# Two buffers for the convolved tile and a second pair of banks ahead of a state-space loop

**Profiler page.** How to read it: one execution, slowest core, us unless ns; L and a number is a source line. 1 busy time by engine, 2 the same in 40 slices (tenths; PEclk the granted TensorE clock), 3 DMA queues, 4 the chain that set the end, 5 groups by cost and what they waited for, 6 DMA issues and landing times. The chain is left out here.

```text
span 3576.5 us, 50214 instructions
## 1 busy us (share of the span) xinstructions
PE 2952.2 (83%) x16336; PEld 2312.9 (65%) x16336; DVE 2157.2 (60%) x3738; ACT 1590.6 (44%) x3214; POOL 1436.8 (40%) x1294
## 2 busy tenths in 40 slices
PE   5899998999998279923599999999999828888898
PEld 4666676676676279922477777777777615555787
DVE  5655655556655257635488888888888582222232
ACT  2434444434433034402367777777777512222221
POOL 2644655555544300030166666666666521111000
PEclk9999999999999589956699999999999958888999
DMA  1000000000000232221133333233232200000000
GB/s 72 1 1 1 16 1 2 15 1 1 7 1 1 107 127 98 88 79 41 59 106 107 96 106 114 86 113 111 92 107 95 92 33 1 6 6 6 0 0 24
DMA packets 122608, 180.64 MB, mean 51 GB/s; under 512 B 11108, under 2 KB 95076, under 8 KB 119528
## 3 DMA queue, kind: packets, MB, share of 16 engines
q1 hardware_dynamic: 119272, 168.99, 14.3%
q0 software_dynamic: 3072, 8.39, 0.7%
HBM read 155.33 MB, written 22.02 MB: 50 GB/s over the span
## 5 line engine op out<-in xcount | busy, mean ns | idle before, releaser
L653 POOL TENSOR_TENSOR attn_probs<-attn_probs,attn_rinv 128x1024 f32<-128x1024 f32 (+6 forms) x256 | 355.7, 1396 | 345.4 <-DVE attn_rinv L503 336.2
L581 ACT ACTIVATE attn_probs<-attn_score,attn_nmax 128x1024 f32<-128x1024 f32 (+6 forms) x256 | 213.5, 834 | 241.9 <-DVE attn_nmax L498 239.7
L388 PE MATMUL attn_bank<-attn_pT,attn_V 128*128 128x512 f32 (+3 forms) x832 | 318.7, 535 | 0.9 <-ACT attn_pT L458 0.9
L645 POOL TENSOR_TENSOR attn_rs<-attn_raw,attn_rope 64x512 f32<-64x512 f32 x160 | 238.7, 1492 | 196.8 <-ACT attn_raw L558 190.5
L407 PE MATMUL attn_score<-attn_kT,attn_qT 128*128 128x512 f32 (+3 forms) x1248 | 308.5, 377 | 6.5 <-ACT attn_probs L581 6.5
L1723 ACT ACTIVATE ssm_decay<-ssm_decay,ssm_tab 128x128 f32<-128x128 f32 x1024 | 312.5, 393 | 0.0
L1782 DVE SCALAR_TENSOR_TENSOR ssm_cv<-ssm_xbank,mamba_conv,ssm_cv 128x1021 f32<-128x1021 f32 (+2 forms) x192 | 245.5, 1279 | 92.3 <-ACT ssm_cv L1698 92.0
L417 PE MATMUL attn_tbank<-main_ident,attn_probs 128*128 128x128 f32 x1376 | 202.7, 280 | 76.5 <-DVE attn_pT L456 58.8
L388 PEld LDWEIGHTS attn_bank<-attn_pT,attn_V 128*128 128x128 f32 x832 | 160.1, 197 | 151.2 <-issue 131.0
L1640 PE MATMUL ssm_ybank<-ssm_wout,ssm_yg 128*128 128x256 f32 x1024 | 245.9, 384 | 3.9 <-issue 3.9
L407 PEld LDWEIGHTS attn_score<-attn_kT,attn_qT 128*128 128x128 f32 x1248 | 217.4, 191 | 42.0 <-issue 6.1
(11 more groups left out here) (271 smaller groups left out, 6449.3 us busy)
## 6 DMA issues: line engine op xcount, KB each, us to landing
ssm_decay<-sums_rows SPq DMA_DIRECT2D x128, 512.0 KB, 3.7
ssm_eacb<-decay_rows SPq DMA_DIRECT2D x224, 128.0 KB, 3.1
ffn_w_in<-moe_w_dram SPq DMA_DIRECT2D x16, 1024.0 KB, 6.1
moe_in<-disp_zeros SPq DMA_DIRECT2D x4, 1280.0 KB, 8.5
ffn_rows<-moe_in SPq DMA_DIRECT2D x8, 640.0 KB, 7.2
moe_out<-ffn_result SPq DMA_DIRECT2D x8, 640.0 KB, 6.5
ssm_wx_in<-ssm_wx_dram SPq DMA_DIRECT2D x8, 512.0 KB, 5.4
ssm_wg_in<-ssm_wg_dram SPq DMA_DIRECT2D x8, 512.0 KB, 4.7
```

What stands on the lines that cost most here:

```text
L388: last = nc.tensor.matmul(out[:, q0:], V[b][:, j, :], pT[c][:, j, q0:], start=(j == 0), stop=(j == nb - 1))
L581: nc.scalar.activation(probs[u % NP][:, 0:keys_of(i)], score[u % 2][:, 0:keys_of(i)], ACT.Exp, bias=nmax[:, u % NP:u % NP + 1], scale=1.0, ...
L645: nc.gpsimd.tensor_tensor(rs[i][lo:lo + DH // 2, :], raw[i][half, :], rope[half, table, c * BANK:(c + 1) * BANK], ALU.mult).then_inc(sin_d ...
L653: nc.gpsimd.tensor_tensor(row, row, rinv[:, u % NP:u % NP + 1].broadcast_to([P, keys_of(i)]), ALU.mult)\
```

**Old kernel.**

- time, median of 3 runs: 3579.52 us (3578.13 to 3589.37)
- profiled execution: own time, span: 3578.34 us, 3576.5 us
- TensorE matmul busy: 2952.2 us (83%)
- VectorE busy: 2157.2 us (60%)
- ScalarE busy: 1590.6 us (44%)
- GpSimd busy: 1436.8 us (40%)
- 2100 to 2300 us, inside the loop: TensorE, VectorE, ScalarE busy: 185.85, 175.36, 145.84 us

**Task.**

```python
x = hBC.transpose(0, 2, 1)                     # channels x tokens
x = conv_general_dilated(x, conv_w, (1,), [(K_ - 1, 0)], ...)   # K_ = 4 taps, one filter per channel
hBC = silu((x + conv_b[None, :, None]).transpose(0, 2, 1))
...
xh = hs.reshape(b, s, H_, P_); D_res = D[:, None] * xh; xh = xh * dt[..., None]
...                                            # state-space products, chunk by chunk
y = (Y_diag + Y_off).reshape(b, s, H_, P_) + D_res
yg = y.reshape(b, s, INTER) * silu(gate)
return (norm_w * (yg * rsqrt(mean(yg * yg) + EPS))) @ out_proj_w.T
```

**Modification.**

`cv` becomes a pair, used in turn by a tile's number. The two accumulators of the in-chunk product, `dbank0` and `dbank1`, become halves of one tile `dbanks`, at the same place and use as before in the loop; in the first five tiles, the even ones are projected into `dbanks` and the odd ones into `xbank`. The waits follow: `tap_now` waits for the `finish_x` of two tiles before, `project_x` of the first tiles for the taps of two tiles before, and `tanh_x` now waits for the `finish_x` of the tile before, as `th` is still one. Ahead of the loop the order becomes: the next tile's taps before the tile's own `finish_x`, and the fifth projection before the two gate projections.

```diff
--- before.py
+++ after.py
@@ -1399,7 +1399,7 @@
         wout = pair("wout", [P, GC, D])
         nw, skip = mem.sb("nw", [P, XC]), mem.sb("skip", [P, XC])
         tab = pair("tab", [P, 4, NT * GH])
-        cv, th = mem.sb("cv", [P, S]), mem.sb("th", [P, S])
+        cv, th = pair("cv", [P, S]), mem.sb("th", [P, S])
         xct = pair("xct", [P, GC, S])
         gate = pair("gate", [P, GC, GB])
         xn = mem.sb("xn", [P, GH, SP_])
@@ -1409,9 +1409,9 @@
         yg = pair("yg", [P, GC, P])
         sq, tmp = mem.sb("sq", [P, GC, P]), mem.sb("tmp", [P, 2, P])
         state, scaled = mem.sb("state", [P, BANK]), mem.sb("scaled", [P, BANK])
-        xbank = mem.ps("xbank", [P, S])
+        xbank, dbanks = mem.ps("xbank", [P, S]), mem.ps("dbanks", [P, S])
         gbank, tbank, sbank, ybank = (mem.ps(n, [P, BANK]) for n in ("gbank", "tbank", "sbank", "ybank"))
-        dbank = [mem.ps(f"dbank{i}", [P, BANK]) for i in range(2)]
+        dbank = [dbanks[:, i * BANK:(i + 1) * BANK] for i in range(2)]
         names = ("consts_in wx_arrived wg_arrived wxh_done wxl_done wgh_done wgl_done skip_ready xp_done tap_done inner "
                  "conv_done tanh_done xc_done gp_done gtanh_done gate_done tx_done xn_copied xdt_done xw_done relu_done ex_done "
                  "m_done off_done t1_done diag_done t3_done yg_done sq_done half_done fold_done sr_done acc_set st_done sd_done "
@@ -1464,6 +1464,10 @@
                 r = r % (HALVES * GC)
                 self.s, self.q = r // GC, r % GC
                 self.m = self.g * (HALVES * GC) + r
+
+                self.early = isinstance(self.m, int) and self.m <= GC
+                self.bank = dbanks if self.early and r % 2 == 0 else xbank
+                self.cv = cv[r % 2]
 
             def weight(self, t):
                 return conv[:, bass.ds(self.g * GC + self.q, 1), t:t + 1].rearrange("p a t -> p (a t)")
@@ -1575,12 +1579,12 @@
             def _(pe):
                 def project_x(k):
                     pe.wait_ge(wxl_done, k.g * GC + k.q + 1)
-                    wait(pe, conv_done, k.m)
+                    wait(pe, conv_done, k.m - 1 if isinstance(k.m, int) and k.m <= GC + 1 else k.m)
                     for c in range(S // BANK):
                         t0 = k.s * S + c * BANK
                         todo = [(w, x, d) for d in range(DK) for w, x in split_products((wx, xT))]
                         for n, (w, x, d) in enumerate(todo):
-                            last = nc.tensor.matmul(xbank[:, c * BANK:(c + 1) * BANK], w[:, k.q, d, :], x[:, d, t0:t0 + BANK],
+                            last = nc.tensor.matmul(k.bank[:, c * BANK:(c + 1) * BANK], w[:, k.q, d, :], x[:, d, t0:t0 + BANK],
                                                     start=(n == 0), stop=(n == len(todo) - 1))
                     last.then_inc(xp_done, 1)
 
@@ -1622,7 +1626,7 @@
                         pe.wait_ge(t1_done, k.links)
                     for h in range(GH):
                         c, f = h // 2, h % 2
-                        last = nc.tensor.matmul(dbank[k.j][f * SP_:(f + 1) * SP_, c * P:(c + 1) * P], xdt[k.j][:, h, :], mT[:, h, :],
+                        last = nc.tensor.matmul(dbanks[f * SP_:(f + 1) * SP_, k.j * BANK + c * P:k.j * BANK + (c + 1) * P], xdt[k.j][:, h, :], mT[:, h, :],
                                                 start=k.first and c == 0, stop=True, skip_group_check=True)
                     last.then_inc(diag_done, 1)
 
@@ -1666,11 +1670,10 @@
                             if exists(fresh.m, CONVS):
                                 project_x(fresh)
 
-                for r in range(GC):
+                for r in range(GC + 1):
                     project_x(Conv(0, r))
                 project_gate(Step(0, 0, 0))
                 project_gate(Step(0, 0, 1))
-                project_x(Conv(0, GC))
                 x_to_rows(Step(0, 0, 0))
                 x_to_rows(Step(0, 0, 1))
                 project_x(Conv(0, GC + 1))
@@ -1693,14 +1696,15 @@
 
                 def tap_now(k):
                     act.wait_ge(xp_done, k.m + 1)
-                    wait(act, xc_done, k.m)
+                    wait(act, xc_done, k.m - 1)
                     act.sem_inc(absorbed_act, 1)
-                    nc.scalar.activation(cv[:, :], xbank[:, :], ACT.Identity, bias=k.weight(CK),
+                    nc.scalar.activation(k.cv[:, :], k.bank[:, :], ACT.Identity, bias=k.weight(CK),
                                          scale=k.weight(HALO)).then_inc(tap_done, 1)
 
                 def tanh_x(k):
                     act.wait_ge(conv_done, k.m + 1)
-                    nc.scalar.activation(th[:, :], cv[:, :], ACT.Tanh, scale=0.5).then_inc(tanh_done, 1)
+                    wait(act, xc_done, k.m)
+                    nc.scalar.activation(th[:, :], k.cv[:, :], ACT.Tanh, scale=0.5).then_inc(tanh_done, 1)
 
                 def tanh_gate(k):
                     act.wait_ge(gp_done, k.n + 1)
@@ -1756,12 +1760,12 @@
                     round_wx(0, q)
                 for j in range(2):
                     round_wg(0, j)
+                tap_now(Conv(0, 0))
                 for r in range(GC):
-                    tap_now(Conv(0, r))
+                    tap_now(Conv(0, r + 1))
                     tanh_x(Conv(0, r))
                 tanh_gate(Step(0, 0, 0))
                 tanh_gate(Step(0, 0, 1))
-                tap_now(Conv(0, GC))
                 tanh_x(Conv(0, GC))
                 exps(Step(0, 0, 0))
                 copy_x(Step(0, 0, 0))
@@ -1779,7 +1783,7 @@
                     else:
                         dve.wait_ge(tap_done, k.m + 1)
                     lag = HALO - t
-                    ins = v.scalar_tensor_tensor(cv[:, lag:], xbank[:, 0:S - lag], k.weight(t), cv[:, lag:], ALU.mult, ALU.add)
+                    ins = v.scalar_tensor_tensor(k.cv[:, lag:], k.bank[:, 0:S - lag], k.weight(t), k.cv[:, lag:], ALU.mult, ALU.add)
                     if t < HALO - 1:
                         ins.then_inc(inner, 1)
                     else:
@@ -1789,7 +1793,7 @@
                     dve.wait_ge(tanh_done, k.m + 1)
                     wait(dve, tx_done, (k.g * HALVES + k.s - 1) * HC)
                     wait(dve, t3_done, (k.g * HALVES + k.s - 1) * HC)
-                    v.scalar_tensor_tensor(xct[k.s][:, k.q, :], th[:, :], 1.0, cv[:, :], ALU.add, ALU.mult).then_inc(xc_done, 1)
+                    v.scalar_tensor_tensor(xct[k.s][:, k.q, :], th[:, :], 1.0, k.cv[:, :], ALU.add, ALU.mult).then_inc(xc_done, 1)
 
                 def finish_gate(k):
                     dve.wait_ge(gtanh_done, k.n + 1)
@@ -1876,14 +1880,14 @@
                 dve.wait_ge(consts_in, 32)
                 v.tensor_scalar(skip[:, :], skip[:, :], 0.5, None, ALU.mult).then_inc(skip_ready, 1)
                 dve.wait_ge(skip_ready, 1)
+                for t in range(HALO):
+                    tap(Conv(0, 0), t)
                 for r in range(GC):
                     for t in range(HALO):
-                        tap(Conv(0, r), t)
+                        tap(Conv(0, r + 1), t)
                     finish_x(Conv(0, r))
                 finish_gate(Step(0, 0, 0))
                 finish_gate(Step(0, 0, 1))
-                for t in range(HALO):
-                    tap(Conv(0, GC), t)
                 finish_x(Conv(0, GC))
                 scale_wout(0, 0)
                 decays(Step(0, 0, 0))
```

**After the run.** The changed kernel takes 3495.74 us (median of 4 runs, 3486.3 to 3501.8) against 3578.82 (3577.4 to 3589.37).

A forecast was written before the change was run, and what follows sets the result against it. The prediction took TensorE, 94% busy, as the real limit, idling for the state that VectorE delivers late. It summed 16 us ahead of the loop and 43 in it to 59 us, giving 3521 us, range 3503 to 3548.

The forecast's parts named there:

- Ahead of the loop: 16 us forecast: Five convolutions before the loop: two pairs of banks cut each period from 10.7 to 6.5 us, four times 4.2, about 16 us.
- In the loop: 43 us forecast: State-space loop: ScalarE's tap no longer waits for the closing product; 80% of TensorE's 54 us idle for the state, 43 us.
- In odd steps it runs close behind TensorE: Odd loop steps: VectorE follows TensorE closely, so only 80% of the 54 us wait was taken, 43 us.
- The way to slower, 109 us: Loop: three taps and mask product stretch 0.47 us each, 109 us against 59 gained, about 3629 us; slower given 0.02.
- VectorE's two waits, 1.9 us per round: Loop, 800 us: VectorE waited 53.3 us for ScalarE's tap and 34.9 for the exponentials, 1.9 us per pair of steps.

**Why the forecast had the mechanism and missed the size.**

A round below is the two steps of the loop in which one tile is made; the loop is taken from ScalarE's tap of the sixth tile to that of the last one, 58 rounds. The main cause of the outcome: with one buffer, ScalarE's tap of a tile waited for VectorE's closing product of the tile before, and the exponentials queued behind that tap; VectorE's product of the exponentials with the mask and the new state came after them, and TensorE stood still for the state. The second buffer takes the closing product out of this chain. With the buffer alone the loop went from 984.2 to 912.5 us and the kernel to 0.9795 of its time; TensorE's weight loads waited 9.7 us for the state where it had been 73.8. The second pair of banks and the order ahead of the loop give the rest: with the old wait put back in the loop the kernel took 0.9941 of the time before.

**Ahead of the loop: 16 us forecast, 19.4 measured.** The step said that the fills drop out of the round and leave ScalarE's tap, three taps and the closing product, 6.5 us where it was 10.7. The third, fourth and fifth tap of ScalarE now follow one another by 6.4 us, and the first four before followed by 10.4 to 11.0, so the step holds for the round. Its sum does not follow the five tiles: four times 4.2 are 16.8, and from the first to the fifth tap 23.8 us are won (46.9 before, 23.1 after). The second tap now waits only for its own fill and comes 3.1 us after the first, where it was 11.0, and the fifth tile, which before came behind both gate projections (its tap 14.9 us after the fourth's), now goes ahead of them. Of this 4.4 us are given back between the fifth tap and the sixth (16.0 us before, 20.4 after). That 16 came near 19.4 is in part luck.

**In the loop: 43 us forecast, 70.3 measured. This is the step that failed, and it failed in its size.** It said that TensorE is the limit and idles for the late state, took that idle time from the rows of TensorE's products (26.2 and 14.4 us in 800, scaled to 54), and then 80% of it. The limit was named rightly; the row understated the wait. From tap to tap the products' rows show 50.4 us of wait before and 3.2 after, the weight loads' rows 73.8 and 9.6. The loads' 64 us match all but 6 of the 70.3. A product's row is counted from the modelled end of the product before, which lies behind the start of the next one when nothing waits: with the wait gone, the product with the state starts at 2226.62 while the transposes are shown until 2226.19 + 0.60 = 2226.79. So a wait shows shorter there, or not at all: one wait of the kernel before has 0.85 us in the products' row and 1.09 in the loads', and from tap to tap the products' rows have 56 waits, the loads' 97, with 23.4 us more, 0.24 per wait. Two other kernels fit. With ScalarE's tap cut short in the kernel before, the loop won 47.8 us, and the loads' wait fell by 44.1, the products' by 40.7; with VectorE's second tap cut short it won 21.2, and they fell by 13.8 and 6.3. The loads' row for the 800 us read beforehand had 43.0 + 16.8 = 59.8 us, which scaled the same way gives 79. The share was set too low as well: 64 of 74 is 87%, not 80, and of the products' rows themselves 47 of 50.4 went, 94%.

**"In odd steps it runs close behind TensorE."** That holds. With about 0.9 us of products per round left out of the changed kernel, only 0.26 us per round were won, and TensorE waited 50.6 us for the state again. After the change TensorE's own work binds, with hardly any slack behind it.

**The way to slower, 109 us by VectorE's operations stretching beside those of others.** It did not come. VectorE's busy time in the loop is 866.9 us before and 871.0 after, and the closing product's median 1.685 and 1.687 us.

**What the forecast had not sorted out** is which part of VectorE's path comes late. It summed VectorE's two waits, 1.9 us per round, as if they were worth the same. In the kernel before, with 1.0 us of VectorE's first tap cut away in each round, the time was the same (0.9995); with 0.8 us of ScalarE's tap cut away it was 0.9877. The wait for the exponentials ended last, and VectorE's first tap stood in its shadow.

The Trainium skill, "Perfetto Trace Analysis", section "Optimization Strategy", advises to look for the gaps on the engine being optimized, to find the semaphore that ends each and what updates it, and so to start or finish those dependencies sooner. This case's trace agrees: TensorE's wait for the state, followed back, led to ScalarE's tap, and with the tap free the loop took 71.7 us less. On TensorE the gap has two rows here, 73.8 us in the loads' and 50.4 in the products', and the larger one is nearer the price.

**What to carry to other kernels.**

Where TensorE is nearly saturated and waits for one late tile, the weight loads' idle time is the better estimate of what removing the wait gives: here it gave 64 us of 70, against 47 by the products' rows, and in two kernels with one operation cut short 44 of 48 and 14 of 21, against 41 and 6. Follow such a wait back through every engine's queue, not only through the data: here the exponentials did not need the convolved tile at all; they stood behind an instruction that waited for its buffer. To learn whether an operation lies in the chain, cut it short and time the kernel: of two operations in the same step, 1.0 us cut from one was worth nothing and 0.8 us cut from the other was worth all of it.

**What was not expected of the hardware.**

The closing product, with two operands in SBUF, and GpSimd's products hold each other up, in either direction. In one place of the changed kernel VectorE begins first and GpSimd's product, 1.04 us in most places, takes 2.03; in another GpSimd began first, and VectorE's takes 1.69 where it took 1.22:

```profile
1997.38 1.22 DVE L1796 SCALAR_TENSOR_TENSOR ssm_xct<-ssm_th,ssm_cv 128x1024 f32<-128x1024 f32 x1
1997.47 2.03 POOL L1923 TENSOR_TENSOR ssm_scaled<-ssm_state,ssm_tab 128x512 f32<-128x512 f32 x1
```

```profile
2218.18 1.04 POOL L1923 TENSOR_TENSOR ssm_scaled<-ssm_state,ssm_tab 128x512 f32<-128x512 f32 x1
```

The closing product beside the second began at 2218.62 and took 1.69 us. There 2218.18 + 1.04 = 2219.22, and from there VectorE's own length would end at 2220.44, where it ended at 2220.31; in the first, 1997.38 + 1.22 = 1998.60, and 0.9 us later GpSimd was done. The Trainium skill, "SBUF — State Buffer", section "Who interferes with whom", has this as an exclusive lock: a VectorE instruction with two inputs in SBUF contends with a GpSimd instruction that reads SBUF, and the order of issue decides who is blocked. These rows agree.

TensorE's granted clock ahead of the loop followed how densely it worked. In the kernel before, 5.4 to 5.5 us of idle lay between the first four fills, and they ran at 0.50 to 0.57 of the full clock (near the 1.2 GHz level), 5.0 to 5.5 us each. In the changed kernel the first fill ran at 0.50 as well, 5.5 us; the second followed it without a pause, at 0.91, 3.3 us, and the third and fourth ran at 1.00 (the 2.4 GHz level), 3.0 us each; the fifth, after 3.4 us of idle, at 0.51 again, 5.46 us. It set no round here: the taps of the third to the fifth tile waited 3.97 to 4.25 us for the closing product, when their fills were over.
